# A decoder layer on eight cores: query sets, the order of attention units, and the order of the split stores

## The edit

`Share` now takes sets of queries apart from parts of tokens. The odd cores have two sets, tiles 5 and 6 (256 columns) and tile 7 (128 columns), both of part 1. Three experts run on the first set alone, five on both sets at once as one job of 384 columns, and the first three are loaded again for the second set: 11 expert loads instead of 8. The self attention of an odd core has eight units instead of four, and each unit fetches the keys. The even cores run the pairs of units in the order C0 C1 C2 S0 S1 C3 S2 S3, join the mixture of the first set ahead of the self part 1, and run six experts instead of four on the first set alone: 14 loads instead of 12. The splits of keys and queries of a part go chunk by chunk, with three slots of parts. Four heads of a 128-column set share one slot of `pt`.

```diff
-    def __init__(self, name, quarters, tiles, own, order, joins, solo):
+    def __init__(self, name, quarters, tiles, sets, order, joins, solo):
         self.name, self.quarters, self.tiles, self.solo = name, quarters, tiles, solo
         self.scanned_tiles = quarters * QTT
         self.start = tuple(sum(tiles[:h]) for h in range(CH))
-        self.own = tuple(last - first for first, last in own)
-        self.own_start = tuple(first for first, _ in own)
-        self.at = tuple(sum(self.own[:h]) for h in range(CH))
-        self.owned = sum(self.own)
-        self.halves = [h for h in range(CH) if self.own[h]]
+        self.own = tuple(last - first for first, last in sets)
+        self.own_start = tuple(first for first, _ in sets)
+        self.at = tuple(sum(self.own[:k]) for k in range(len(sets)))
+        self.owned, self.sets = sum(self.own), range(len(sets))
+        self.part = tuple(self.part_of(first) for first in self.own_start)
         self.started = (slice(0, QTT), slice(QTT, self.scanned_tiles))
         self.blocks = {CROSS: [(0, SB), (SB, SB)], SELF: [(n * P, P) for n in range(sum(tiles))]}
         self.order = [("CS".index(at[0]), 2 * int(at[1]) + pair) for at in order.split() for pair in range(2)]
         self.joins = [("CSM".index(at[0]), int(at[1])) for at in joins.split()]
         self.norms = {join: sum(2 if s == SELF else 1 for s, _ in self.joins[:i]) for i, join in enumerate(self.joins)}
-        self.split_order = [(CROSS, 0, 0)] + [
-            (s, which, h) for s, h in self.joins if s != MIX
-            for which in ((1,) if s == CROSS else (0, 1) if self.own[h] else (0,))]
+        self.splits = [(CROSS, 0, 0, c) for c in range(KD)]
+        for s, h in self.joins:
+            if s != MIX:
+                self.splits += [(*of, c) for c in range(KD) for of in self.splits_of(s, h)]
         self.plan_jobs()
 
+    def sets_of(self, part):
+        return [k for k in self.sets if self.part[k] == part]
+
+    def splits_of(self, s, part):
+        if s == CROSS:
+            return [(CROSS, 1, part)]
+        return [(SELF, 0, part)] + [(SELF, 1, k) for k in self.sets_of(part)]
...
-        columns = [(self.at[h] * P, self.own[h] * P) for h in self.halves]
-        if len(columns) == 1:
-            loads = [[(e, *columns[0])] for e in range(E)]
-        else:
-            loads = [[(e, *columns[0])] for e in range(self.solo)]
-            loads += [[(e, *part) for part in columns] for e in range(self.solo, E)]
-            loads += [[(e, *columns[1])] for e in range(self.solo)]
+        columns = [(self.at[k] * P, self.own[k] * P) for k in self.sets]
+        both = [(0, self.owned * P)] if self.owned * P <= BANK else columns
+        loads = [[(e, *columns[0])] for e in range(self.solo)]
+        loads += [[(e, *part) for part in both] for e in range(self.solo, E)]
+        loads += [[(e, *columns[1])] for e in range(self.solo)]
...
+    def slot_heads(self, s, h):
+        return 4 if self.wide(s, h) == P else 2
...
+        if self.part[0] == 1:
+            return (n + 1) % 2 * HG * T
+        if k == 0:
             return HG * (5 * P + g % 3 * self.width(0))
-        return g % 3 * HG * 5 * P
+        return (g + 1) % 3 * HG * 5 * P
...
-EARLIER = Share("early_", 3, (3, 2), ((0, 3), (3, 5)), "C0 C1 C2 C3 S0 S1 S2 S3", "C0 C1 S0 S1 M0 M1", 4)
-
-LATER = Share("late_", 4, (4, 4), ((0, 0), (5, 8)), "C0 C1 C2 C3 S2 S3", "C0 C1 S0 S1 M1", 0)
+EARLIER = Share("early_", 3, (3, 2), ((0, 3), (3, 5)), "C0 C1 C2 S0 S1 C3 S2 S3", "C0 C1 S0 M0 S1 M1", 6)
+
+LATER = Share("late_", 4, (4, 4), ((5, 7), (7, 8)), "C0 C1 C2 C3 S0 S1 S2 S3", "C0 C1 S0 S1 M0 M1", 3)
+
+SLOTS = 3
...
-    def split(self, s, which, h):
-
-        for c in range(KD):
-            at = (s, which, h, c)
+    def split(self, s, part, of=None):
+
+        made = None
+        for at in [(*one, c) for c in range(KD) for one in of or self.share.splits_of(s, part)]:
+            scale = self.share.relative("split", *at)
             done = yield from self.through("act", "split", *at)
             yield 3, done
             side, duration = ("pool", WORK_US["part_pool"]) if on_pool(*at) else ("dve", WORK_US["part_dve"])
-            done = self.work(side, duration * self.share.relative("split", *at), "part", *at, after=done)
+            done = self.work(side, duration * scale, "part", *at, after=done)
             yield 3, 0.0
-            if c > 0:
+            if made is not None:
                 yield 0.0, made - 0.5
-                self.add("store", s, which, h, c - 1)
-                self.stored[s, which, h, c - 1] = made + STORED
-            made = done
-        self.late = ("store", s, which, h, KD - 1), done + STORED
+                self.add("store", *before)
+                self.stored[before] = made + STORED
+            made, before = done, at
+        self.late = ("store", *at), done + STORED
...
+        for k in self.share.sets_of(h):
+            self.work("dve", 0.42 * self.share.own[k], "s_norm3", k)
+        yield from self.split(SELF, h)
+        yield 2, 0.0
+        self.store_late()
...
-        full, parts = sb("full", [P, KD, QW]), sb("parts", [P, KD, 3, QW], BF16)
+        full, parts = sb("full", [P, 2, QW]), sb("parts", [P, SLOTS, 3, QW], BF16)
...
+        def in_slot(s, n, index):
+            heads, w = share.slot_heads(s, n // G), wide(s, n)
+            if w < BANK and heads * w <= BANK:
+                return pt[:, index % PTS, 0, 0:heads * w].rearrange("p (j k) -> p j k", j=heads)
+            return pt[:, index % PTS, :, 0:w]
...
-                if I > 0:
-                    act.wait_ge(parts_made[c], I)
-                nc.scalar.activation(full[:, c, 0:width], banks(use)[:, 0:width], ACT.Identity,
+                if I >= 2:
+                    wait_parts(act, I - 2)
+                nc.scalar.activation(full[:, I % 2, 0:width], banks(use)[:, 0:width], ACT.Identity,
...
-                    act.wait_ge(pv_done, (index - PTS) // 2 + 1)
+                    act.wait_ge(pv_done, plan.slot_used[index - PTS])
...
-                wait_stored(sp, g // 2, split_index(s, 0, 0 if s == CROSS else h))
+                last = 0 if s == CROSS else share.part[h]
+                for half in range(last + 1):
+                    wait_stored(sp, split_index(s, 0, half, g // 2))
```

More of the change, by code:

```diff
@@ L246, in last_step, with needs, last_job @@
         return self.load_steps[load][-1]
[L248 to L256, removed]
+    def needs(self, job):
+        _, c0, w = self.jobs[job]
+        return 1 + max(k for k in self.sets if self.at[k] * P < c0 + w)
+    def last_job(self, k):
+        return max(j for j, (_, c0, w) in enumerate(self.jobs) if c0 <= self.at[k] * P < c0 + w)
     def count(self, s, h):
@@ L268, in part_of, with keys_loaded @@
         return max(h for h in range(CH) if self.start[h] <= tile)
+    def slot_heads(self, s, h):
+        return 4 if self.wide(s, h) == P else 2
     def row_heads(self, s, h):
         return min(2 * BANK // self.wide(s, h), HG)
+    def keys_loaded(self, s, n):
+        return 1 + (0 if s == CROSS else sum(self.part[k] + 1 for k in self.sets if k <= n // G))
     def projections(self, s, h):
@@ L283, in keys_at @@
     def keys_at(self, s, n):
-        h, g = divmod(n, G)
+        k, g = divmod(n, G)
         if s == CROSS:
             return g * HG * S
-        if self.own[0] == 0:
-            return (g + 1) % 2 * HG * T
-        if h == 0:
+        if self.part[0] == 1:
+            return (n + 1) % 2 * HG * T
+        if k == 0:
             return HG * (5 * P + g % 3 * self.width(0))
-        return g % 3 * HG * 5 * P
+        return (g + 1) % 3 * HG * 5 * P
     def keys_span(self, s, n):
         at = self.keys_at(s, n % G if s == CROSS else n)
-        return at, at + HG * (S if s == CROSS else sum(self.tiles[:n // G + 1]) * P)
+        return at, at + HG * (S if s == CROSS else sum(self.tiles[:self.part[n // G] + 1]) * P)
     def keys_free(self, n):
@@ L372, in __init__ @@
         self.filled, self.evictions = 0, {"act": 0, "dve": 0}
-        self.pt_base, self.pts, self.pv_end, self.pvs = {}, 0, {}, 0
+        self.pt_base, self.pts, self.pv_end, self.pvs, self.slot_used = {}, 0, {}, 0, {}
         self.firsts, self.late = {}, None
@@ L589, in values_of @@
         self.pvs += 1
+        for j in range(0, HG, self.share.slot_heads(s, n // G)):
+            self.slot_used[self.pt_base[s, n, block, j]] = self.pvs
         self.add("pv", s, n, block, a, self.pvs)
@@ L599, in second_pass @@
             for j in range(0, HG, per):
-                if j % 2 == 0:
+                if j % self.share.slot_heads(s, n // G) == 0:
                     self.pt_base[s, n, i, j] = self.pts
@@ L671, in early_context @@
         yield 1, done
-        yield from self.split(CROSS, 0, 0)
+        yield from self.split(CROSS, 0, [(CROSS, 0, 0)])
         yield 0.0, lambda: self.tables
@@ L689, in join_cross @@
         yield 2, done
-        yield from self.split(CROSS, 1, h)
```

(59 more changed lines are left out.)

47 lines of the change are left out of this document (26 added, 21 removed).

## What the kernel has to compute

```python
x = x + mamba(layernorm(x))            # a scan over 1024 tokens, D=256
x = x + cross(layernorm(x), ctx)       # 16 heads of 16, 154 context rows
h = _ln(x, ln1_g, ln1_b)               # x here is a layernorm of the stream
q, k, v = h @ Wq + bq, h @ Wk + bk, h @ Wv + bv
scores = jnp.where(causal, q @ k.T / 4, -inf)          # self attention, causal
a = softmax(scores) @ v @ Wo + bo + x
h2 = _ln(a, ln2_g, ln2_b)
logits = h2 @ Wr + br                  # top 2 of 8 experts
mid = gelu(einsum('bsd,edf->bsef', h2, e_w1) + e_b1)   # F = 1024, all 8 experts are computed
moe = einsum('bse,bsed->bsd', w, einsum('bsef,efd->bsed', mid, e_w2) + e_b2)
```

## The kernel as it stood

| | before |
|---|---|
| median of 3 runs (lowest, highest) | 686.3 us (648.02, 691.33) |
| profiled execution, own time | 644.97 us |
| its span on the slowest core (core 3, odd) | 643.5 us |
| spans of the even cores 0, 2, 4, 6 | 639.7, 635.2, 638.0, 635.9 us |
| spans of the odd cores 1, 3, 5, 7 | 633.2, 643.5, 637.2, 636.3 us |
| core 3: TensorE, VectorE, ScalarE, GpSimd busy | 82%, 64%, 37%, 22% |

### Its profile

One profiled execution on the slowest core, in us unless ns is written; L12 is line 12 of the kernel. 1 busy time (PEld: TensorE's weight loads), 2 busy tenths in 40 slices (PEclk: granted clock), 3 DMA queues, 4 the chain that ended last, 5 costly groups with the idle time before them and its releaser, 6 DMA issues.

```text
span 643.5 us, 7910 instructions; the slowest of 8 cores (633.2 to 643.5 us)
## 1 busy us (share of the span) xinstructions
PE 526.4 (82%) x2941; PEld 376.8 (59%) x2941; DVE 411.2 (64%) x814; ACT 235.8 (37%) x456; POOL 144.4 (22%) x117
## 2 busy tenths in 40 slices
PE   4598768989766987899937479898965999999996
PEld 0377657878555843344414233233324999999995
DVE  1759775979997656987555593629134466666664
ACT  0242203222110156775501028262731455545531
POOL 0155104114131011501000000000000466656630
PEclk9598969989797869996977669877895899999999
DMA  2722000000032005230100700120000544444410
GB/s 63 206 67 60 0 1 1 1 2 0 1 97 59 1 24 155 75 99 1 49 0 26 195 1 27 42 66 3 0 2 1 144 144 143 144 141 127 137 39 24
DMA packets 32733, 38.09 MB, mean 59 GB/s; under 512 B 7649, under 2 KB 25644, under 8 KB 32684
## 3 DMA queue, kind: packets, MB, share of 16 engines
q1 hardware_dynamic: 32687, 37.51, 21.3%
HBM read 33.11 MB, written 4.38 MB: 58 GB/s over the span
## 4 chain that ended last, share of the span: by engine, by line
PE 53%; DVE 21%; ACT 6%; issue 3%; DMA 3%; SPq 1%; POOL 1%; DVEq 0%
PE late_PS L1706 10%; PE late_PS L1722 10%; DVE late_mx L2263 6%; PE late_PS L1614 5%; PE late_PS L1592 4%; ACT late_pt L1869 3%; PE late_PS L1445 3%; PE late_PS L1298 3%; PE late_PS L1460 2%; PE late_PS L1625 2%; PE late_PS L1561 2%; PE late_PS L1449 2%; PE late_PS L1306 2%; DVE late_V L2176 1%; DVE late_oT L2292 1%
## 5 line engine op out<-in xcount | busy, mean ns | idle before, releaser
L2565 POOL TENSOR_TENSOR late_w<-late_w_in,late_w 128x512 fp32r<-128x512 f32 x64 | 83.1, 1302 | 94.7 <-ACT late_w L1898 94.7
L2263 DVE TENSOR_REDUCE late_mx<-late_PS 128x2 f32<-128x308 f32 (+3 forms) x112 | 75.6, 733 | 38.0 <-PE late_PS L1565 25.0
L1869 ACT ACTIVATE late_pt<-late_PS 128x384 f32<-128x384 f32 (+3 forms) x192 | 80.9, 520 | 43.8 <-PE late_PS L1592 40.1
L1706 PE MATMUL late_PS<-late_h,late_w 128*128 128x384 f32 x384 | 78.5, 340 | 0.0
L1722 PE MATMUL late_PS<-late_mid,late_w 128*128 128x384 f32 x384 | 77.0, 335 | 0.5 <-DVE late_mid L2444 0.5
L1706 PEld LDWEIGHTS late_PS<-late_h,late_w 128*128 128x128 f32 x384 | 69.2, 192 | 0.7 <-issue 0.7
L1561 PE MATMUL late_PS<-late_keys,late_qs 96*128 96x154 bf16 (+1 forms) x224 | 52.2, 345 | 20.6 <-issue 7.9
L1722 PEld LDWEIGHTS late_PS<-late_mid,late_w 128*128 128x128 f32 x384 | 67.0, 188 | 1.3 <-DVE late_mid L2444 0.8
L2442 DVE CAST late_mid<-late_PS 128x384 fp32r<-128x384 f32 x64 | 35.6, 557 | 47.0 <-ACT late_PS L1909 46.9
L1909 ACT ACTIVATE late_PS<-late_PS,late_eb 128x384 f32<-128x384 f32 x64 | 35.5, 555 | 69.7 <-PE late_PS L1706 69.7
L2493 POOL TENSOR_TENSOR late_sc<-late_sc,late_half 128x4 f32<-128x4 f32 (+1 forms) x7 | 7.0, 1001 | 231.7 <-DVE late_sc L2368 144.6
(11 more groups left out here) (253 smaller groups left out, 843.9 us busy)
## 6 DMA issues: line engine op xcount, KB each, us to landing
late_w_in<-in_L_ffn_e_w SPq DMA_DIRECT2D x64, 256.0 KB, 3.4
late_xq_store<-late_parts SPq DMA_DIRECT2D x4, 384.0 KB, 2.6
late_qs<-late_xq_store SPq DMA_DIRECT2D x8, 192.0 KB, 3.6
late_k_store<-late_parts SPq DMA_DIRECT2D x4, 384.0 KB, 2.5
late_keys<-late_k_store SPq DMA_DIRECT2D x8, 192.0 KB, 3.3
late_shares<-late_w_store SPq DMA_DIRECT2D x8, 192.0 KB, 4.1
late_w_mamba<-in_L_attn_in_proj_w SPq DMA_DIRECT2D x1, 1024.0 KB, 9.5
late_w_mamba<-in_L_attn_A_proj_w SPq DMA_DIRECT2D x1, 1024.0 KB, 6.0
```

The source lines that it names most:

```text
L1706: m = nc.tensor.matmul(banks(use)[:, i * w:(i + 1) * w], w1[:, load % 2, k, a, f * P:(f + 1) * P], h2[:, k, bb, c0:c0 + w], start=(k == 0 ...
L1869: nc.scalar.activation(pt[0:ksz, index % PTS, j0 % 2:j0 % 2 + per, a:w], banks(use)[0:ksz, 0:per * w].rearrange("p (j k) -> p j k", j=per) ...
L2263: nc.vector.tensor_reduce(mx[:, unit(s, n) % 2, t, j0:j0 + per], src, AX.X, ALU.max).then_inc(evicted["dve"], 1)
L2565: nc.gpsimd.tensor_tensor(piece_to(load, i, 1), piece_from(load, i), piece_to(load, i, 0).bitcast(F32), ALU.subtract).then_inc(lo_made, 1)
```

## Expected

TensorE, and GpSimd's weight loads in the 128-column stage, were to bound the odd cores: join at 468, then 15 attention, 34, 84 and 31 experts, 8 tail, 4 lost, 644 us. Predicted 646 us, between 630 and 690.

## On the chip

The kernel now needs 7.8% more time.

| | before | after |
|---|---|---|
| median of 4 runs (lowest, highest) | 667.16 us (643.88, 691.33) | 696.62 us (694.03, 698.12) |
| ratio of undisturbed runs, 95% interval | | 1.078 (1.069 to 1.087) |
| profiled execution, own time | 644.97 us | 697.8 us |
| spans of the even cores 0, 2, 4, 6 (mean) | 637.2 us | 668.0, 664.6, 666.4, 664.1 (665.8) |
| spans of the odd cores 1, 3, 5, 7 (mean) | 637.6 us | 685.2, 696.4, 690.7, 683.8 (689.0) |

The change is slower by 7.8%. Two of the four runs of before (686.3 and 691.33 us), and later one of the four with the splits by chunk alone (699.97 us), were slowed by a disturbed clock, so the medians are not to be compared, and the ratio is. Both roles lost: the odd cores 51 us and the even cores 29 us. Only the odd cores' loss shows in the time.

The account below looks back on a forecast made before the run.

Parts of the forecast that it names:

- slow narrow multiplies and a lower clock: Whole kernel: the cases for which the range's top of 690 us was kept, against 646 us predicted.
- the odd cores' sum: Odd cores, from first join to end: join 468 us, then attention, experts, tail and join loss, to 644 us against 643.5.
- the first join: Odd cores: first set's attention ends at 442 us, its join takes perhaps 26 us beside attention, ending at 468.
- these 19 us: Odd cores after 468 us: about 15 us of second set's attention owed by TensorE, and 4 us lost at the second join.
- the five shared experts: Odd cores: five experts on 384 columns, 96 multiplies each at 0.175 us, take 84 us.
- the last stage: Odd cores: three repeated experts on 128 columns, set by GpSimd's 10.4 us a load, take 31 us.
- the tail: End of the odd cores: 8 us after the experts.
- The step that the forecast took from a straight line: 128-column expert multiplies: the line through 384 and 256 columns gives 0.064 us each, 6 us an expert.
- The rival that was named: 128-column fp32r multiplies at plain fp32 pace, 0.216 us: 31 us more, 675 us; slower by over 2% had 0.38.
- The even cores: Experts already fill TensorE from before 489 us; earlier self units let them start sooner, worth 5 to 10 us.

## Afterwards

### Why the prediction was wrong

The forecast was 646 us, no change, with a range up to 690, whose top was kept for slow narrow multiplies and a lower clock; the kernel takes 697 us. Two terms that the odd cores' sum had too small decide it, and the even cores went the other way than forecast.

**The main cause.** The odd cores run three experts again on 128 columns at the end. This stage takes 61 us (630.8 to 692.3 on core 3), where the forecast had 31, and this is the larger of the two steps that failed: the sum had no term for the clock. GpSimd makes the second part of each weight, and behind the first 48 multiplies of the stage TensorE waited 1.97 us for it. Within 1 us of the end of this wait its granted clock fell, and it was 0.50, 1.2 GHz, to the end, with TensorE 20.0 of 20 us busy. The last 240 of the 288 multiplies ran at 0.213 us instead of 0.11, which is 25 us. Three runs bear on it: with the stage on 256 columns TensorE never waited, the clock stayed at 1.0 and the odd cores gained 23 us; with each 128-column multiply issued twice TensorE never waited, the clock stayed at 1.0 and twice the work took 67 us instead of 61; with half of GpSimd's work there moved to VectorE the waits were under 1.3 us and three of four odd cores kept full clock and ended at 670 us on average, 19 us earlier, while the fourth lost the clock behind a wait of 0.93 us. So the stream of narrow multiplies does not lower the clock by itself, and the loss comes behind a wait; why one short wait cost it and others did not stays open.

**The second cause.** The forecast let the experts on the first set run under the attention of the second and put the second join near 521 us (468, and 15 of attention, 34 of experts, 4 lost). It came at 544 us. That is 23 us later. Of these, 11 were lost by the first join: the first set's attention ended at 447 us (forecast 442) and its join at 479 (468). The other 12 lie between the two joins, 65 us instead of 53. There the forecast had 15 us of attention left and 4 of join, 19 in all. With no expert under the attention it took 40 us from the end of the first join (477) to the first expert multiply (517), so these 19 us were the term that was too small. The second join then came 16 us later than the single one before (500.7), which is the price of two sets alone. The three experts under the attention delayed it by 27 us more and were worth 3 x 96 x 0.119 = 34 us, so this work, done early, gave back only 7 us. These are figures of core 3; on the mean of the four odd cores the 16 and 27 us are 18 and 24.

Together: 23 us at the join, 3 in the five shared experts (86.5 us, forecast 84) and 30 in the last stage, less 4 in the tail, are 52 of the 53 us between the 644 us of the sum and the 697 measured.

**The step that the forecast took from a straight line.** From 0.175 us at 384 and 0.119 at 256 columns it went on to 0.064 at 128. Measured at full clock it is 0.109 to 0.112: half the columns save less than a tenth of the time. The Trainium skill, "TensorE: Matmul & The Clock Gate", section "LDWEIGHTS (loading the stationary operand)", prices a weight load by its columns over 1.2, 107 ns for 128; the 0.109 us at full clock agrees with that as a floor. Pricing the narrow multiply too low cost little by itself, since GpSimd's 10.4 us an expert (8 x 1.30) was in the sum and 96 x 0.11 is 10.6. But the two are so close that no slack is left, and the trace shows how the wait of 1.97 us came about. ScalarE makes the first part of each weight, and it takes the results of the 24 multiplies of a step before it goes on with weights. It waited 2.58 us for them, and GpSimd waited 2.96 us for ScalarE before it made the four pieces that TensorE then waited for (core 3):

```profile
633.60 1.12 ACT L1944 ACTIVATE late_PS<-late_PS,late_eb 128x128 f32<-128x128 f32 x4 [2.58 <-PE late_PS L1741]
635.33 4.98 POOL L2601 TENSOR_TENSOR late_w<-late_w_in,late_w 128x512 fp32r<-128x512 f32 x4 [2.96 <-ACT late_w L1933]
```

With half of each piece made by VectorE, TensorE still waited 0.86 us at this place, behind 3.50 us in which GpSimd waited for ScalarE. So the rate of GpSimd, which the forecast had right, is only a part of the wait; how much the order of ScalarE's work adds was not tried.

**The rival that was named.** The forecast's strongest way to be slower was that narrow fp32r multiplies run at plain fp32 pace, 0.216 us, for 675 us. The measured 0.213 us looks like it and is not: at full clock the same multiply takes 0.109 us, and the doubled stream ran whole at 0.111. The pace fitted by chance, for a wrong reason, and the 675 us of this rival are 22 too few, since the later join was not in it.

**The even cores.** Forecast 5 to 10 us earlier, measured 29 us later. The first set's experts did begin earlier, at 352 instead of 376 us, but the keys for the second set's attention were stored 95 us later, at 380 instead of 285 us. SyncE's queue of core 0 in the changed kernel, the first store of these keys and the fetch behind it:

```profile
380.31 0.37 SPq L2673 DMA_DIRECT2D early_k_store<-early_parts  x1
...
383.45 3.66 SPq L2693 DMA_DIRECT2D early_keys<-early_k_store  x6
```

One part is shown: with the order and joins of before and the splits by chunk, the new place of the second set's keys alone made these cores 13 to 16 us slower (655.1 against 638.7 us; 13 if each is compared with the executions of before beside it), as it held back a fetch by 24 us. In the full change that fetch has to wait for the store at 380 us anyway. With order, joins, solo experts and that line as before the cores end at 638.7 us, so the 29 us go with these four together. The late store by itself is not shown to be their cause: with the two joins exchanged the store came at 349 us and the fetch at 351, and the cores gained nothing (668.2 against 665.8). What moved is where TensorE stood idle. On core 0 of the changed kernel it was busy 25.4 of the 40 us from 380 to 420, at a clock of 0.74; with the joins exchanged it was busy 25.7 of the 40 us from 340 to 380, at 0.59; before, it was busy 33 us or more in each 40 us between 300 and 500. How much is the cross pair moved behind the self units, and how much the six experts on the first set, was not tried. The forecast did not look at where the keys go, though the edit was in the diff.

### What to carry to other kernels

Before a narrow stage is priced, find the floor of a multiply with its weight load, and compare what TensorE needs per load with what the engines that prepare the weights need: when they are nearly equal there is no slack for the order in which these engines do their other work, and here the clock that was lost behind one wait of 2 us cost 25 us. Work that is put under another stage has to be charged for what it delays there, so read when the delayed stage ends, and not only how much idle time TensorE had. An edit to where a buffer lies is an edit to when it may be filled.

### What the runs showed of the hardware

- A TensorE stream of 128-column fp32r multiplies keeps a full clock that it has (0.111 us each, clock 1.00 for 60 us), and did not regain it once it was lost behind a wait: 50 us at 0.50 with 20.0 of 20 us busy, on each of the four odd cores. The Trainium skill's section "What's actually happening", in "TensorE: Matmul & The Clock Gate", says that activity releases the throttle; the busy share of this stage did not. Wider multiplies did regain it on the same core: behind the second join 6 of 384 columns took 2.09 us and 12 of 256 took 2.47, about twice their time at full clock, and from 548.7 us on 6 of 384 took 1.07 us.
- Whether a wait costs the clock is not certain: four of four odd cores of the changed kernel lost it behind one of 1.96 or 1.97 us, and with half of GpSimd's work moved one core kept it over 1.25 us and another lost it behind 0.93 us.
- At half clock the 128-column multiply takes 0.213 us, about twice its time at full clock, so its floor scales with the clock.
